# A decayed-attention step with its scans, state update and expert routing put in another order

### What does this kernel compute?

```python
h = layernorm(x) * (1 + ca) + sa                      # modulation by a condition
q, k, v = silu(h @ Wq.T), silu(h @ Wk.T), silu(h @ Wv.T)
f = log_sigmoid(h @ Wf.T)                             # one decay per head and token
k = k / norm(k)
S = exp(f[t]) * S + outer(k[t], v[t])                 # state of each head, over 1024 tokens
o[t] = q[t] @ S
o = layernorm(o * sigmoid(h @ Wg1.T @ Wg2.T)) * ln_w
x = x + ga * (o @ Wo.T)

h = layernorm(x) * (1 + cb) + sb
w = softmax(h @ Wg + bg); top_w, top_idx = top_k(w, 2); top_w = top_w / sum(top_w)
out = sum over the 2 experts e of top_w * (gelu(h @ W1[e] + b1[e]) @ W2[e] + b2[e])
x = x + gb * (layernorm(out) * gamma + beta)
```

### Which lines change?

The order within a step is changed on all five engines. The load of a step's decays is issued in two halves with a semaphore each. Three of the four scans of step n + 1 stay in step n, but later in it; the fourth is done in step n + 1 itself. The decayed keys are made in halves, one of them in the step that uses them; the state update stands after the third scores instead of ahead of the first. The routing drops the sum of the two one-hots and the two small additions on VectorE: the one-hots are written in bf16 straight from the indices, TensorE adds both, the counts so far and the base of each expert (1 matmul, 8 more from the second step on, 6 and 2, in place of 5 in all), GpSimd keeps the counts, ScalarE writes the codes into the rows, and the positions of step n - 2 are read out in step n instead of at the end of step n - 1. The diff, cut to its core:

```diff
             def load_decays(n):
 
                 wait(sp, S("PV_done"), n - 1)
-                for c in range(NC):
-                    sp.dma_start(ab_of[n % 2][c * C:(c + 1) * C], a_rows[c, n * B:(n + 1) * B].rearrange("u w -> (u w)").partition_broadcast(C)).then_inc(S(f"a_in{n % 2}"), 16)
+                for h in range(2):
+                    for c in range(NC):
+                        sp.dma_start(ab_of[n % 2][c * C:(c + 1) * C, h * 2 * W:(h + 1) * 2 * W],
+                                     a_rows[c, n * B + 2 * h:n * B + 2 * h + 2].rearrange("u w -> (u w)").partition_broadcast(C)).then_inc(S(f"a_in{n % 2 * 2 + h}"), 16)
...
+            def send_codes(q):
+
+                m = q % 2
+                act.wait_ge(S("index_ready"), q + 1)
+                wait(act, S(f"rows_out{m}"), 16 * 2 * B * (q // 2))
+                nc.scalar.activation(h2x[m][:, :, P + 1:P + 2], CA["token_code"][:, q * B:(q + 1) * B].unsqueeze(2), ACT.Copy)
+                nc.scalar.activation(h2x[m][:, :, P:P + 1], idx8[:, :].rearrange("p (b j) -> p b j", j=8)[:, :, 0:1], ACT.Copy).then_inc(S("code_ready"), 1)
+
             def act_step(n, A=True, more=True, main=True):
-                if main: take_updates(n)
                 if A: evacuate_on(n - 1)
                 if A: deviation_AB(n - 1, 0, "A")
-                if more: spread_q(n + 1)
+                if more: spread_q(n + 1, 0, 2)
+                if main: take_updates(n)
                 if A: evacuate_x2(n - 1)
+                if more: spread_q(n + 1, 2, 4)
                 if A: deviation_AB(n - 1, 1, "B")
                 if A: scale_B(n - 1)
                 if more: spread_decay(n + 1)
                 if more: spread_values(n + 1)
+                if A: send_codes(n - 1)
...
             def state_updates(n):
 
                 m = n % 2
-                pe.wait_ge(S("kd_ready"), n + 1)
+                pe.wait_ge(S("kd_ready"), 2 * n + 2)
...
             def rank(q):
-                pe.wait_ge(S("M_ready"), q + 1)
-                wait(pe, S("base_ready"), q)
+                pe.wait_ge(S("hot_ready"), q + 1)
+                wait(pe, S("counted"), q)
                 wait(pe, S("logits_ready"), q + 1)
-                m, dst = q % 2, ps[0][:, W // 2:W // 2 + B * E]
-                nc.tensor.matmul(dst, beforeb[:, :], Mb[m][:, :], start=True, stop=False)
-                for b in range(B - 1):
-                    nc.tensor.matmul(dst[:, (b + 1) * E:].rearrange("p (b e) -> p b e", e=E), onesb[:, :],
-                                     Mb[m][:, b * E:(b + 1) * E].unsqueeze(1).to_broadcast([P, B - 1 - b, E]), start=False, stop=False)
-                nc.tensor.matmul(dst.rearrange("p (b e) -> p b e", e=E), onesb[:, :], macc[m][:, :].unsqueeze(1).to_broadcast([P, B, E]),
-                                 start=False, stop=True).then_inc(S("rank_done"), 1)
+                hot, dst = oh[q % 2], ps[0][:, W // 2:W // 2 + B * E]
+                every = dst.rearrange("p (b e) -> p b e", e=E)
+                nc.tensor.matmul(every, onesb[:, :], basebf[:, :].unsqueeze(1).to_broadcast([P, B, E]), start=True, stop=False)
+                if q > 0:
+                    for a in range(2 * B):
+                        nc.tensor.matmul(every, onesb[:, :], macc[:, a * E:(a + 1) * E].unsqueeze(1).to_broadcast([P, B, E]), start=False, stop=False)
+                for k in range(2):
+                    for b in range(B - 1):
+                        at = (k * B + b) * E
+                        nc.tensor.matmul(dst[:, (b + 1) * E:].rearrange("p (b e) -> p b e", e=E), onesb[:, :],
+                                         hot[:, at:at + E].unsqueeze(1).to_broadcast([P, B - 1 - b, E]), start=False, stop=False)
+                for k in range(2):
+                    last = nc.tensor.matmul(dst, beforeb[:, :], hot[:, k * B * E:(k + 1) * B * E], start=False, stop=k == 1)
+                last.then_inc(S("rank_done"), 1)
 
             def pe_step(n, A=True):
-                state_updates(n)
                 scores(n, 0)
                 if A: turn_on(n - 1)
                 scores(n, 1)
                 if A: output_projection(n - 1)
                 scores(n, 2)
+                state_updates(n)
                 if A: turn_x2(n - 1)
                 scores(n, 3)
                 if A: router(n - 1)
...
             def decay_rows(n, b):
                 t = n * B + b
-                dve.wait_ge(S(f"a_in{n % 2}"), 16 * NC * (n // 2 + 1))
+                dve.wait_ge(S(f"a_in{n % 2 * 2 + b // 2}"), 16 * NC * (n // 2 + 1))
                 nc.vector.tensor_tensor_scan(ab[t % 8], ab[t % 8], diag[:, :], 0.0, ALU.mult, ALU.add).then_inc(S("E_ready"), 1)
...
-                dve.wait_ge(S("kd_ready"), n + 1)
+                dve.wait_ge(S("kd_ready"), 2 * n + b // 2 + 1)
...
-                wait(dve, S("hot_ready"), q)
-                idx = idx8[:, :].rearrange("p (b j) -> p b j", j=8)
-                nc.vector.tensor_copy(top_f[:, :].rearrange("p (k b) -> p b k", b=B), idx[:, :, 0:2]).then_inc(S("choice_ready"), 1)
-                wait(dve, S(f"rows_out{m}"), 16 * 2 * B * (q // 2))
-                nc.vector.tensor_copy(h2x[m][:, :, P:P + 1], idx[:, :, 0:1]).then_inc(S("choice_ready"), 1)
-                nc.vector.tensor_copy(h2x[m][:, :, P + 1:P + 2], CA["token_code"][:, q * B:(q + 1) * B].unsqueeze(2))
-                dve.wait_ge(S("choice_ready"), 2 * q + 2)
-                wait(dve, S("rank_picked"), q)
-                nc.vector.tensor_tensor(oh[:, :].rearrange("p (a e) -> p a e", e=E), CA["expert_iota"].unsqueeze(1).to_broadcast([P, 2 * B, E]),
-                                        top_f[:, :].unsqueeze(2).to_broadcast([P, 2 * B, E]), ALU.is_equal).then_inc(S("hot_ready"), 1)
-                dve.wait_ge(S("hot_ready"), q + 1)
                 wait(dve, S("rank_done"), q - 1)
-                nc.vector.tensor_tensor(Mb[m][:, :], oh[:, 0:B * E], oh[:, B * E:2 * B * E], ALU.add).then_inc(S("M_ready"), 1)
+                wait(dve, S("counted"), q - 1)
+                wait(dve, S("rank_picked"), q - 1)
+                choice = idx8[:, :].rearrange("p (b j) -> p j b", j=8)[:, 0:2]
+                nc.vector.tensor_tensor(oh[m][:, :].rearrange("p (k b e) -> p k b e", k=2, e=E), CA["expert_iota"].unsqueeze(1).unsqueeze(1).to_broadcast([P, 2, B, E]),
+                                        choice.unsqueeze(3).to_broadcast([P, 2, B, E]), ALU.is_equal).then_inc(S("hot_ready"), 1)
 
             def place_rows(q):
                 m = q % 2
-                dve.wait_ge(S("M_ready"), q + 1)
-                wait(dve, S("base_ready"), q)
-                nc.vector.tensor_reduce(msum[:, :], Mb[m][:, :].rearrange("p (b e) -> p e b", e=E), AX, ALU.add).then_inc(S("Msum_ready"), 1)
                 dve.wait_ge(S("rank_done"), q + 1)
-                wait(dve, S("rank_picked"), q)
-                nc.vector.tensor_tensor(rb[:, :].rearrange("p (b e) -> p b e", e=E), ps[0][:, W // 2:W // 2 + B * E].rearrange("p (b e) -> p b e", e=E),
-                                        CA["expert_base"].unsqueeze(1).to_broadcast([P, B, E]), ALU.add).then_inc(S("rank_based"), 1)
-                dve.wait_ge(S("Msum_ready"), q + 1)
-                nc.vector.tensor_tensor(macc[1 - m][:, :], macc[m][:, :], msum[:, :], ALU.add).then_inc(S("base_ready"), 1)
-                dve.wait_ge(S("rank_based"), q + 1)
                 wait(dve, S("rank_summed"), q)
-                nc.vector.tensor_tensor(opos[:, :].rearrange("p (k c) -> p k c", k=2), oh[:, :].rearrange("p (k c) -> p k c", k=2),
-                                        rb[:, :].unsqueeze(1).to_broadcast([P, 2, B * E]), ALU.mult).then_inc(S("rank_picked"), 1)
+                nc.vector.tensor_tensor(opos[:, :].rearrange("p (k c) -> p k c", k=2), oh[m][:, :].rearrange("p (k c) -> p k c", k=2),
+                                        ps[0][:, W // 2:W // 2 + B * E].unsqueeze(1).to_broadcast([P, 2, B * E]), ALU.mult).then_inc(S("rank_picked"), 1)
                 dve.wait_ge(S("rank_picked"), q + 1)
                 wait(dve, S("pos_ready"), q)
                 nc.vector.tensor_reduce(pos_f[:, :], opos[:, :].rearrange("p (a e) -> p a e", e=E), AX, ALU.add).then_inc(S("rank_summed"), 1)
@@ -1132,32 +1137,31 @@
                 wait(dve, S(f"rows_out{m}"), 16 * 2 * B * (q // 2))
                 nc.vector.tensor_copy(pos[m][:, :], pos_f[:, :]).then_inc(S("pos_ready"), 1)
 
-            def dve_step(n, A=True, more=True):
-                if A:
-                    take_state_terms(n - 1)
-                    add_values(n - 1)
-                    gate_values(n - 1)
+            def dve_step(n, more=True):
+                q = n - 1
+                add_values(q)
+                gate_values(q)
                 weigh(n, 0)
-                if A: stats_A(n - 1)
+                if q > 0: place_rows(q - 1)
+                stats_A(q)
+                decay_rows(n, 3)
+                weigh(n, 1)
+                factors_A(q)
```

(162 more changed lines are left out.)

### What does the profiler show before the change?

One profiled execution on the slowest core, in us unless ns is written; L12 is line 12 of the kernel. 1 busy time (PEld: TensorE's weight loads), 2 busy tenths in 40 slices (PEclk: granted clock), 3 DMA queues, 4 the chain that ended last, 5 costly groups with the idle time before them and its releaser, 6 DMA issues.

```text
span 499.3 us, 16102 instructions
## 1 busy us (share of the span) xinstructions
PE 320.7 (64%) x5453; PEld 258.6 (52%) x5454; DVE 358.2 (72%) x1208; ACT 244.3 (49%) x463; POOL 218.0 (44%) x202
## 2 busy tenths in 40 slices
PE   1897876556565666747530788878888989991000
PEld 1564543444444354535420678878888888881000
DVE  5578759798979798798963366666666666651996
ACT  1174475446445354633222346555555655551873
POOL 1048720208574655747567044654554443442000
PEclk9999898565566655655555699999999999997555
DMA  7801700304041931560012121211211212214943
GB/s 207 149 0 21 161 6 8 87 3 109 24 125 52 256 81 51 147 197 31 26 38 85 29 59 49 56 48 52 58 49 56 58 48 58 56 47 103 224 95 84
DMA packets 41218, 38.61 MB, mean 77 GB/s; under 512 B 9533, under 2 KB 35648, under 8 KB 40144
## 3 DMA queue, kind: packets, MB, share of 16 engines
q1 hardware_dynamic: 33648, 27.51, 23.7%
q0 software_dynamic: 4352, 8.47, 5.3%
q10 hardware_dynamic: 3168, 1.94, 1.4%
HBM read 25.75 MB, written 12.67 MB: 77 GB/s over the span
## 4 chain that ended last, share of the span: by engine, by line
DMA 21%; DVE 20%; PE 19%; issue 14%; SPq 3%; ACT 1%; POOL 1%; DVEq 1%; ACTq 0%; POOLq 0%
DMA work<-sorted_rows 12%; PE ps L833 8%; DMA work<-a_rows 7%; PE ps L703 3%; PE ps4x L715 2%; DVE work L1013 2%; DVE work L1038 2%; PE ps L825 2%; DVE work L1263 2%; SPq L302 2%; DVE work L998 2%; DVE work L1305 2%; DVE xs L1061 2%; DVE work L1261 1%; POOL sorted_rows L1394 1%
## 5 line engine op out<-in xcount | busy, mean ns | idle before, releaser
L1449 POOL DMA_INDIRECT y_rows<-work x72 | 70.9, 984 | 99.6 <-DVE work L1278 94.4
L1394 POOL DMA_INDIRECT sorted_rows<-h2x,pos x64 | 70.2, 1097 | 27.5 <-issue 17.1
L833 PE MATMUL ps<-work,gz 128*128 128x128 f32 x576 | 80.8, 285 | 0.2 <-issue 0.2
L840 PE MATMUL ps4x<-kv,work 128*128 x576 | 78.2, 279 | 0.9 <-ACT work L547 0.9
L1273 DVE TENSOR_TENSOR work<-ps,gz 128x512 f32<-128x512 f32 x72 | 49.6, 690 | 39.2 <-PE ps L833 39.2
L547 ACT ACTIVATE work<-work 128x512 f32<-128x512 f32 x72 | 45.4, 630 | 65.2 <-DVE work L1273 41.9
L833 PEld LDWEIGHTS ps<-work,gz 128*128 128x128 f32 x576 | 71.7, 196 | 2.3 <-issue 0.3
L840 PEld LDWEIGHTS ps4x<-kv,work 128*128 128x128 f32 x576 | 70.9, 194 | 1.3 <-issue 1.3
L542 ACT ACTIVATE gz<-qk 128x644 f32 x72 | 53.2, 740 | 12.5 <-issue 8.2
L998 DVE TENSOR_TENSOR_SCAN work<-work,diag 128x512 f32<-128x512 f32 x32 | 39.3, 1236 | 10.6 <-DMA work<-a_rows 10.5
L825 PE MATMUL ps<-ct,work 128*128 128x128 f32 x72 | 22.1, 307 | 36.1 <-DMA work<-sorted_rows 36.1
(11 more groups left out here) (201 smaller groups left out, 680.2 us busy)
## 6 DMA issues: line engine op xcount, KB each, us to landing
work<-a_rows SPq DMA_DIRECT2D x32, 256.0 KB, 5.4
work<-sorted_rows SPq DMA_DIRECT2D x72, 65.0 KB, 1.8
qk<-y_rows SPq DMA_DIRECT2D x32, 128.0 KB, 4.6
qk<-in_w SPq DMA_DIRECT2D x1, 2048.0 KB, 11.7
out_x<-xs SPq DMA_DIRECT2D x32, 64.0 KB, 1.8
y_rows<-work POOLq DMA_INDIRECT x72, 2.3
xs<-in_x SPq DMA_DIRECT2D x4, 256.0 KB, 8.3
sorted_rows<-h2x,pos POOLq DMA_INDIRECT x64, 2.7
```

What stands on the lines that cost most here:

```text
L833: last = nc.tensor.matmul(ps[2 + m][:, c * P:(c + 1) * P], w1e[m4][:, c * P:(c + 1) * P], xTe[m], start=True, stop=True)
L840: last = nc.tensor.matmul(ps[4 + m][:, 0:P], ge[m][:, c * P:(c + 1) * P], w2s[:, bass.ds(e * F + c * P, P)], start=(c == 0), stop=(c == FC ...
L1394: nc.gpsimd.indirect_dma_start(sorted_rows, bass.IndirectOffsetOnAxis(ap=pos[q % 2][:, k * B + b:k * B + b + 1], axis=0), h2x[q % 2][:, b, ...
L1449: nc.gpsimd.indirect_dma_start(y_rows, bass.IndirectOffsetOnAxis(ap=idy[m].bitcast(I32), axis=0), ye[m], None, bounds_check=bound, oob_is_ ...
```

### What were the times without the change?

| what | value |
|---|---|
| median time of 3 runs | 496.48 us |
| the profiled execution: its time, its span | 501.12 us, 499.3 us |
| mean granted TensorE clock of it | 0.768 |
| busy in the span: PE, DVE, ACT, POOL | 320.7, 358.2, 244.3, 218.0 us |
| DVE busy from 100 to 240 us, in stretches of 20 us | 19.04, 17.60, 17.52, 16.98, 18.00, 16.57, 17.65 us |
| chain that ended last: its share in the loads of a_rows | 7% of the span |

### What happened to the run time?

Change in run time: -3.8%.

The changed kernel takes 479.4 us (median of 4 runs, 478.27 to 480.78) against 497.4 us for the kernel before (4 runs, 493.97 to 500.38): ratio 0.9621, 95% interval 0.9578 to 0.9664. That is 18.0 us less by the medians.

What follows compares the result with a forecast made beforehand. VectorE, almost without a gap, was taken to bound the 22.41 us attention steps. Six steps at 3.4 us (20 us) and 1.5 us from the last, start and tail cancelling, made 22 us less: 475 us, between 466 and 486.

Steps and rivals of the forecast that it cites:

- A step of 19.0 us: Attention steps, roughly 95 to 245 us: 4.1 us saved, 0.5 to 1 back, so 3.4 less for each of six.
- The wait for the decays: VectorE's wait for broadcast decays in each attention step: later first scan and halved load hide nearly all of 1.75 us.
- Routing work of 2.4 us a step: VectorE's index cast, sum into Mb, running count and four shorter operations leave each attention step: 2.4 us less.
- The later state update: Mid-step, the state update hangs on GpSimd and ScalarE before the state scan: 0.5 to 1 us of new wait.
- The last step: Last attention step: no load to wait for, so it gives 1.5 us.
- start and tail cancel within a microsecond: The kernel's start and tail: their changes cancel within a microsecond.
- GpSimd's eight sends ahead of the values: Counter-case in each attention step: 10.7 us of sends delay values and keys; step 22.8 us, kernel 499; no own chance.

### Why the prediction held, and which of its steps did not

The main cause of the 18.0 us: a step of the attention fell from 22.42 to 19.16 us because VectorE, which works through its list in order, hardly waits in it any more. Idle time gave 2.3 us of the 3.3, its work 0.9. In the kernels tried, a step got shorter only as far as three limits that lay close together were lifted together: the loop from the weighted values through the load of the decays and the scans back to the weighted values; TensorE's work between two steps; and VectorE's own list. The runs show it: with the first scan moved alone the kernel took 495.8 us, with the new routing alone 494.98, with both 488.57 (497.14 for the kernel before beside these three), with the state update behind the third scores as well 487.34, with the third scan behind the last weighing 484.18 (498.66 beside these two), and with everything 479.4 (497.4). With the routing's work gone VectorE's idle time was 5.2 us a step, and each further move in this row brought it down, to 3.7, 3.5, 2.5 and 0.5. The times of neighbours among the last four differ by no more than the uncertainty of their ratios; there the argument rests on the steps and waits of the profiles.

**A step of 19.0 us (22.4 less 3.4).** Held: 19.16, but in part by luck. The forecast took 1.75 us of wait and 2.4 of work off a step and put 0.5 to 1 of new wait on. Measured, VectorE's idle time fell by 2.3 and its work by 0.9: the new wait did not come, and 1.8 us of work came that the forecast did not have. The misses nearly cancel.

From the first gating to that of step 6, six steps gave 20.7 us in the profiles where 20 were forecast. The total was forecast as 22 us less and 475 us; 18.0 and 479.4 came. The profiled span fell by 22.9, so the forecast is nearer to the profiles than to the medians. The profiled execution before was 3.7 us over its median; where these 3.7 us lie is open. Of the 22.9, 1.9 lie behind the first rows of the experts (222.2 us before, 220.3 after), where the change alters no order.

**The wait for the decays (1.75 us a step) is hidden by the later scan and by the half load.** It went in the changed kernel, and the half load had no part in it: with whole loads the kernel takes 479.71 us. But the price was read as if the wait stood by itself. With that scan alone moved, waits for TensorE took its place, 6.8 us of waits in all between 112 and 208 us in place of 8.0: the scan had covered the wait for the output projection and the scores.

**Routing work of 2.4 us a step leaves VectorE's list; the one-hot, the scans and the weighings stay as they are.** The first half held: with the new routing alone VectorE's work fell from 19.6 to 16.9 us a step, by 2.7. The second half is the step that failed. The instructions stay, but their price does not: in the changed kernel VectorE's work is 18.6 us a step, so some 1.8 of the 2.7 us come back. I call an operation held when it takes longer because an instruction of the other engine runs beside it. In the changed kernel the tensor operations of GpSimd run one after the other at the end of the step, and hold what VectorE does there: the one-hot takes 1.29 us (0.22 with no tensor operation of GpSimd beside it), the third scan 2.32 (1.21), the gating 0.91 (0.69), 2.4 us a step together. With the new routing alone the scans took 1.21 and the one-hot 0.35 us: GpSimd's operation beside the one-hot was nearly over when it began, and the others ran mostly beside an addition with an input from PSUM, TensorE's memory for results, or while VectorE waited for TensorE. In the kernel before, the one-hot and the sum of the two one-hots were held by 1.0 and 0.85 us: that sum is an operation of 0.19 us at 260.15, with no tensor operation on GpSimd, and of 1.04 us at 158.88, beside one. So taking out a held operation saved its hold, and the new order of GpSimd and VectorE made other holds, which the forecast put at nothing.

The kernel before, VectorE and GpSimd beside it:

```profile
260.15 0.19 DVE L1111 TENSOR_TENSOR Mb<-oh 128x32 bf16<-128x32 f32 x1
```

```profile
158.72 1.16 POOL L1378 TENSOR_TENSOR work<-kv,work 128x512 f32<-128x512 f32 x1
```

The one-hot with the new routing alone, and GpSimd beside it:

```profile
154.35 0.35 DVE L1120 TENSOR_TENSOR oh<-ct,idx 128x64 bf16<-128x64 f32 x1
```

```profile
153.34 1.28 POOL L1388 TENSOR_TENSOR h2x<-work,mod 128x512 f32<-128x512 f32 x1 [1.72 <-ACT work L459]
```

The Trainium skill states this in "SBUF — State Buffer", section "SBUF: two separate sides": the pair of ports that VectorE and GpSimd share is locked for a whole instruction, and a VectorE operation with two inputs in SBUF counts against a GpSimd operation that reads SBUF. The trace agrees with that rule: in the changed kernel the scan with two SBUF inputs took 2.32 us, while the addition at 149.30 with one input from PSUM took 0.65 us beside a running GpSimd operation, no longer than at other places (0.65 to 0.69).

**The later state update costs 0.5 to 1 us of new wait.** It did not: the wait ahead of the state scan was 0.6 us in all between 112 and 208 us. The move took a wait away instead: with the state update still at the front of the step, after the scan and the routing were changed, VectorE stood 8.1 us in five steps waiting for the first scores, 1.92 us in one of them and as long as the update's 1.93. With the update behind the third scores this wait was gone, and a step fell from 20.61 to 20.30 us, since the load was waited for again. What the move is worth in the changed kernel no run shows.

**The last step gives 1.5 us; start and tail cancel within a microsecond.** The first half missed: from gating to gating the last step went from 17.10 to 17.64 us, since VectorE now waits 2.75 us for the weighted values there. The second half held: the first gating comes 2.0 us earlier (94.67 against 96.67), and the tail got 1.2 us longer. The 2.0 us may be chance, as with the whole loads the first gating came at 96.33. From the last gating to the first rows of the experts (277.10 before, 256.05 after) it takes 30.57 us in place of 29.41. Positions come one step later, so all sixteen sends start behind the last gating, and the last eight wait for GpSimd; but the last send ends only 0.4 us later after the gating than before. The other 0.8 us lie behind it, where the chain that ends last goes through the zero rows that ScalarE's queue writes into the list.

VectorE, GpSimd and the zero rows in the tail of the changed kernel:

```profile
224.76 0.69 DVE L1047 TENSOR_TENSOR work<-work,ps 128x512 f32<-128x512 f32 x1 [2.75 <-PE ps L712]
```

```profile
227.13 1.01 POOL L1402 DMA_INDIRECT sorted_rows<-h2x,pos  x1 [1.42 <-DVE pos L1138]
...
237.00 1.27 POOL L1393 TENSOR_TENSOR h2x<-work,mod 128x512 f32<-128x512 f32 x1
...
240.34 1.00 POOL L1402 DMA_INDIRECT sorted_rows<-h2x,pos  x1 [0.55 <-issue]
...
249.47 0.96 POOL L1402 DMA_INDIRECT sorted_rows<-h2x,pos  x1 [0.30 <-issue]
```

```profile
250.13 2.78 DMA sorted_rows<-zero_rows
```

The last positions are done at 238.31 (VectorE, a cast at 236.99 that takes 1.32 us beside GpSimd's 237.00 and 0.17 elsewhere), but their sends start at 240.34, behind those of the step before and the modulation on GpSimd; before, the last sends followed their positions at once (261.66 and 261.94).

**GpSimd's eight sends ahead of the values could make a step 22.8 us.** This did not come: from 90 to 220 us ScalarE waited for these values 1.2 us in all, five times.

What stays open: whether the third scan, put where GpSimd does no tensor operation, would shorten a step by its 1.1 us. It wasn't tried; TensorE's weighted values end only about when VectorE asks for them (168.75 against 168.79 in one step), so it may bring less.

### What carries over to other kernels?

When a step is a loop over several engines, the saving of one wait or one list is bounded by the next loop, so write down the lengths of all of them (here the load's loop, TensorE's work between steps, VectorE's list) before adding up savings: parts that gave 1 us (within the noise) and 2 us alone gave 8.6 together and 18 with the rest. An operation in front of a wait may be what covers the next wait; look at what stands behind it before moving it. A VectorE operation that takes a microsecond beside a GpSimd tensor operation and 0.2 us elsewhere is held. Taking it out saves the hold, here 0.85 us, but any new order makes holds of its own, here 2.4 us a step: look at what will run beside GpSimd's tensor operations before counting on the saving.

### What was not expected of the hardware?

The hold goes both ways and reaches the row sends: a send of GpSimd that takes 0.96 us alone took 1.91 at 159.85 beside VectorE's state scan of 159.50 to 160.99.

Within the 128 matmuls of the weighted values TensorE stops once a step for something that the profile doesn't show, before and after the change (7.7 us in six steps before, 7.6 after, 1.9 at the longest). It lies in the loop of the load and in TensorE's work between steps. In the kernel before it comes behind the 74th, 84th, 95th, 105th, 116th and 126th of the 128, some ten matmuls later in each step, so it keeps an even distance in TensorE's instructions and does not belong to one matmul; its cause stays open.
